# Keys read back from DRAM in four groups of four heads, each with a signal of its own, in place of four heads and twelve

## The chip, the cores and the metric

The kernel runs as one program on the 8 cores of a Trainium2 chip. The metric is the device time of the slowest core, in microseconds; smaller is better. The cores don't speak to each other: each writes its own part of the output, and four cores share one of the two batch entries.

## What is computed

Six residual layers on `x` (2 x 128 x 128), with a context of 2 x 2048 x 128. The change lies in the fourth.

```python
x = x + L0_xattn(layernorm(x), ctx)            # one head of 128, 2048 keys
x = x + L0_attn(layernorm(x))                  # decayed linear attention
x = x + L0_ffn(layernorm(x))                   # 8 experts, top 2
x = x + L1_xattn(layernorm(x), ctx, fside, mask)
x = x + L1_attn(layernorm(x))                  # causal self attention, one head
x = x + L1_ffn(layernorm(x))                   # soft mixture, 16 experts x 64 slots

def L1_xattn(query, key_in, group_prob, mask): # 16 heads of 8
    q = split_heads(query @ wq + wq_b)
    k = split_heads(key_in @ wk + wk_b)
    v = split_heads(key_in @ wv + wv_b)
    logits = q k^T / sqrt(8) + (1 - mask) * -1e9
    attn = softmax(logits) * group_prob
    return concat(attn v) @ wo + wo_b
```

All inputs and outputs are float32.

## The kernel before

Each engine has its own block of instructions, written out by hand in the order in which it runs them; engines meet only by semaphores (`wait_ge`, `then_inc`). Every core computes all 128 rows of its batch entry through all layers, and only at the end its own quarter of the output columns.

The sixteen heads of the fourth layer are 8 wide. To use TensorE at bf16 and still be exact to about float32, a key is split in three bf16 parts (`PARTS`) whose sum it is. The keys of all 2048 positions are computed once (`kp_psum`, in the first layer's shadow) as 128 rows of head and dimension by position, split by ScalarE and VectorE (`first_part`, `second_part`, `third_part`, `without_first`) into `k_parts`, and have then to be laid out anew: `keys` holds for each head 56 rows (8 of the third part, and 48 in which the first two parts of each row stand three times, once for each part of the query), for positions 0 to 1023 from partition 0 on and for 1024 to 2047 from partition 64 on. A change of partition goes through DRAM: SyncE writes `k_parts` to `k_dram` by six transfers (line 267), waits for all six (`k_saved`), and reads them back into `keys`, for a group of heads at a time, with eight transfers: for each of the two halves three of 16 rows (line 273) and one of 8 rows (line 275). One row of one head is 2 KB in a piece. The groups are heads 0 to 3 (`FIRST_HEADS = 4`), signal `keys_in0`, and heads 4 to 15, signal `keys_in1`. All of it goes over SyncE's one queue. Behind it in the same block stand the loads of the last layer's weights, `wu`, `wd`, `bd` and `wg` (lines 280 to 287), for which no data is missing by then, and after the last head's scores the biases (line 291), into the keys' own space.

Then comes the attention loop, one round for each head. TensorE: `scores(i)` (four products of 56 rows by 512 positions, line 1027), sixteen transposes of the exponentials of 128 x 128 in four quarters (`transpose_quarter`, line 1046), and 32 products with the values for a pair of heads, half of them in each round (`weigh_values`, line 1065). VectorE: `mask_scores` (line 720), which adds the mask to 128 x 2048 scores and takes the minimum, and two of the four quarters' products with `g_t` (`by_group`, line 730). ScalarE: the exponential of 128 x 2048 (line 432) and the copies of the two other quarters (line 441), which GpSimd multiplies (line 346). TensorE's order in a round is: three quarters of head i, scores of head i + 2, the fourth quarter, the values of the pair before. So `scores(i)` waits for `scores_masked` of the head before (there is one set of four banks for scores) and at head 4 for `keys_in1`.

`keep_busy` puts products on ones, which nobody reads, in places where TensorE would idle.

Of the kernel before, what the change touches and what calls it, by code (L numbers as in the profile page):

```python
# [25 lines left out]
HEADS, DH = 16, 8  # L26
PARTS = 3
# [13 lines left out]
CAUSAL = 1e30  # L41
FAR = 3e38
PAIRS_OF_HEADS = HEADS // 2
FIRST_HEADS = 4

QUERY_GROUPS = ((0,), (1, 2, 3), (4, 5, 6, 7), (8, 9, 10, 11), (12, 13, 14, 15))
QUERY_BANKS = (3, 4, 5, 6, 7)
# [37 lines left out]
var_ready rstd_ready xn_ready xnt_psum xnt_ready  # L85
fold_src fold_psum fold_ready qp_psum qp_ready row_psum
mask1_ready s0_psum s0_masked s0_args s0_exp pt0_psum pt0_ready pt0_late o0_psum o0_ready y0_psum
kp_psum kp_first kp_left kp_second k_parts k_saved keys_in0 keys_in1 vp_psum v_copied v_ready
decay_exp decay_one decay_log rw_psum rw_ready v0_psum v0_ready st_psum sm_ready ro_psum
h0_psum rl_psum logits_max router_exp gelu0_ready hw_ready ht_psum ht_first ht_ready f0_psum  # L90
q1_psum q_parts qr_psum queries_ready
# [28 lines left out]
def build(nc, a, out, k_dram):  # L120
    with ExitStack() as ctx:
# [3 lines left out]
        s = {name: ctx.enter_context(nc.semaphore(name)) for name in SIGNALS}  # L125
# [19 lines left out]
        k_parts = saved[:, :].bitcast(BF16).rearrange("p (r t) -> p r t", r=PARTS)  # L145
# [101 lines left out]
        @block.sync  # L247
        def _(sp):
            sp.dma_start(start[:, :], a["start"]).then_inc(s["start_in"], 16)
            sp.dma_start(first[:, :], a["first"]).then_inc(s["first_in"], 16)  # L250
            for half in range(2):
                at = slice(half * HALF, (half + 1) * HALF)
                sp.dma_start(ctx_t[:, at], a["ctx_t"][:, at]).then_inc(s[f"ctxt_in{half}"], 16)
                sp.dma_start(mask0[:, at].bitcast(I32), a["mask0"][:, at]).then_inc(s[f"mask0_in{half}"], 16)
            sp.dma_start(ctx_r, a["ctx_r"]).then_inc(s["ctxr_in"], 16)
            sp.dma_start(se[:, :, :], a["slots"]).then_inc(s["slots_in"], 16)
            sp.dma_start(second[:, :], a["second"]).then_inc(s["second_in"], 16)
            sp.dma_start(third[:, :], a["third"]).then_inc(s["third_in"], 16)
            sp.dma_start(mask1[:, :].bitcast(I32), a["mask1"]).then_inc(s["mask1_in"], 16)
            sp.dma_start(g_t[:, :, :], a["g_t"]).then_inc(s["g_in"], 16)  # L260


            for half in range(2):
                sp.wait_ge(s["k_parts"], 2 * half + 2)
                at = slice(half * HALF, (half + 1) * HALF)
                for p in range(PARTS):
                    sp.dma_start(by_head[half, :, p], k_parts[:, p, at]).then_inc(s["k_saved"], 16)
            sp.wait_ge(s["k_saved"], 16 * 2 * PARTS)
            for n, heads in enumerate((slice(0, FIRST_HEADS), slice(FIRST_HEADS, HEADS))):
                for tile in range(2):  # L270
                    row = TILE * tile
                    for r in range(PARTS):
                        sp.dma_start(keys[row + DH + r:row + ROWS:PARTS, heads, :],  # L273
                                     by_head[tile, heads, 0:2].rearrange("h p d t -> (p d) h t")).then_inc(s[f"keys_in{n}"], 16)
                    sp.dma_start(keys[row:row + DH, heads, :],  # L275
                                 by_head[tile, heads, 2].rearrange("h d t -> d h t")).then_inc(s[f"keys_in{n}"], 16)

            sp.wait_ge(s["s0_masked"], 4)
            sp.wait_ge(s["k_parts"], 4)
            sp.dma_start(wu, a["wu"]).then_inc(s["wu_in"], 16)  # L280
            sp.dma_start(wd, a["wd"]).then_inc(s["wd_in"], 16)
            sp.dma_start(bd, a["bd"]).then_inc(s["bd_in"], 16)

            sp.wait_ge(s["kp_psum"], 4)
            sp.wait_ge(s["vp_psum"], 4)
            sp.wait_ge(s["o0_psum"], 1)
            sp.dma_start(wg, a["wg"]).then_inc(s["wg_in"], 16)

            sp.wait_ge(s["scores_psum"], HEADS)
            for j in range(2):  # L290
                sp.dma_start(bias[j * SLOTS:(j + 1) * SLOTS], a["bgu"][j].unsqueeze(0).to_broadcast([SLOTS, PAIRS, 2, F1]))\
                  .then_inc(s["bias_in"], 16)
            sp.wait_ge(s["out_ready"], 1)
            sp.dma_start(out, y_out[:, :]).then_inc(s["out_saved"], 16)
            sp.wait_ge(s["out_saved"], 16)
# [576 lines left out]
        def _(pe):  # L872
# [139 lines left out]
            def scores(i):  # L1012

                if i == 0:
                    pe.wait_ge(s["keys_in0"], 16 * 2 * (PARTS + 1))
                    pe.wait_ge(s["v_copied"], 4)
                if i == FIRST_HEADS:
                    pe.wait_ge(s["keys_in1"], 16 * 2 * (PARTS + 1))
                for n, heads in enumerate(QUERY_GROUPS):
                    if i == heads[0]:  # L1020
                        pe.wait_ge(s["queries_ready"], n + 1)
                if i:
                    pe.wait_ge(s["scores_masked"], i)
                for half in range(2):
                    for tile in range(2):
                        rows = slice(TILE * tile, TILE * tile + ROWS)
                        ins = mm(ps[:, 2 * tile + half, :], queries[rows, i, :], keys[rows, i, half * 512:(half + 1) * 512],  # L1027
                                 start=True, stop=True)
                ins.then_inc(s["scores_psum"], 1)
# [49 lines left out]
            spread_queries(0)  # L1079
            spread_queries(1)  # L1080
            scores(0)
            for n in range(2, 5):
                spread_queries(n)
            scores(1)
            pe.wait_ge(s["queries_ready"], 4)
            keep_busy("first exponentials", 6)
            for i in range(HEADS):
                for n in range(3):
                    transpose_quarter(i, n)
                if i % 2 == 0 and i >= 4:  # L1090
                    gather_heads(i // 2 - 2)
                if i + 2 < HEADS:
                    scores(i + 2)
                transpose_quarter(i, 3)
                if i >= 2:
                    weigh_values(i // 2 - 1, i % 2)
# [221 lines left out]
```

## Time and profile before

| | us |
|---|---|
| median of 3 runs | 164.08 |
| lowest and highest | 162.9, 164.49 |
| the profiled execution | 163.63 |
| its span on the slowest core (core 7) | 161.4 |
| spans of all cores | 156.6 to 161.4 |
| TensorE busy, of the span | 138.4 (86%) |
| VectorE busy | 110.8 (69%) |
| ScalarE busy | 89.2 (55%) |
| GpSimd busy | 54.8 (34%) |

The span is the time from the first to the last instruction of a core. A chain of waits is followed back from the last instruction; its shares say on what the end hung. Idle time before an instruction stands in square brackets with what ended it. The granted clock (PEclk) is a share of TensorE's full 2.4 GHz.

### The profile page before, as it was taken

Reading aid. Unit: us, or ns where it says so; the run is one execution under the profiler, and the core shown is the slowest. Engines: PE = TensorE matmul, PEld = TensorE weight load, DVE = VectorE, ACT = ScalarE, POOL = GpSimd, SP = SyncE. Lnnn points to the kernel's source line nnn. Section 1 sums busy time; section 2 is a strip of 40 time slices with the busy share of each in tenths; the row PEclk is TensorE's granted clock in tenths of the full one; section 3 lists DMA queues with packets and bytes.
Section 4 is the critical chain, followed back from the end, with each engine's and each line's share of the span. In section 5 each row is a group of like instructions: output and inputs, shape, how many; then the busy total and the mean of one; then the engine's idle time right before and its main releaser. Section 6 shows DMA issues by size and latency. Waiting matters only on the chain.

```text
span 161.4 us, 2872 instructions; the slowest of 8 cores (156.6 to 161.4 us)
## 1 busy us (share of the span) xinstructions
PE 138.4 (86%) x1088; PEld 94.2 (58%) x1088; DVE 110.9 (69%) x248; ACT 89.3 (55%) x147; POOL 54.8 (34%) x63
## 2 busy tenths in 40 slices
PE   7689797559689985199999999999998868999994
PEld 7543397448557853046666656666766757455553
DVE  1345568765665889057999999999664445798862
ACT  3440687817414769245887989898910312564340
POOL 5500000210119465333467676766694110000000
PEclk9969889995975599858999999999999997799997
DMA  7899998665899999799200000000796000000000
GB/s 134 170 374 294 324 339 311 220 196 132 181 147 160 137 173 131 224 408 335 93 0 4 0 0 0 6 2 0 154 236 138 0 0 0 0 0 4 0 2 4
DMA packets 5501, 20.31 MB, mean 126 GB/s; under 512 B 752, under 2 KB 1008, under 8 KB 4720
## 3 DMA queue, kind: packets, MB, share of 16 engines
q1 hardware_dynamic: 5488, 20.13, 50.1%
q8 instruction: 8, 0.13, 0.3%
q14 instruction: 5, 0.04, 0.1%
HBM read 18.54 MB, written 1.59 MB: 125 GB/s over the span
## 4 chain that ended last, share of the span: by engine, by line
PE 50%; DMA 22%; SPq 8%; DVE 7%; issue 6%; ACT 3%; POOL 1%; POOLq 0%; DVEq 0%
PE ps L1046 18%; DMA keys_space<-k_dram 13%; PE ps L1065 10%; DMA early<-in_mask 7%; SPq L273 5%; PE ps L1027 4%; PE ps L1161 4%; DMA k_dram<-saved 2%; PE ps L1143 2%; PE ps L1170 2%; PE ps L1138 2%; PE ps L1181 2%; SPq L275 1%; DVE lg L584 1%; PE ps L1212 1%
## 5 line engine op out<-in xcount | busy, mean ns | idle before, releaser
L346 POOL TENSOR_TENSOR weighted<-pc,g_t 128x512 f32<-128x512 f32 x30 | 37.8, 1280 | 27.6 <-ACT pc L441 27.6
L720 DVE CUSTOM_DVE_ANT_0 lg<-ps,mask 128x2048 f32<-128x2048 f32 x16 | 36.7, 2291 | 10.2 <-PE ps L1027 9.8
L1046 PE MATMUL ps<-start,lg 128*128 128x128 f32 x256 | 37.3, 294 | 0.9 <-ACT lg L432 0.9
L1046 PEld LDWEIGHTS ps<-start,lg 128*128 128x128 f32 x256 | 29.8, 149 | 13.6 <-issue 8.9
L432 ACT ACTIVATE lg<-lg,cols 128x2048 f32<-128x2048 f32 x16 | 32.1, 2007 | 8.5 <-DVE cols L720 8.5
L730 DVE TENSOR_TENSOR weighted<-ps,g_t 128x512 f32<-128x512 f32 x34 | 21.9, 684 | 3.5 <-PE ps L1046 3.5
L441 ACT ACTIVATE pc<-ps 128x512 f32<-128x512 f32 x30 | 16.3, 583 | 6.0 <-PE ps L1046 5.9
L310 POOL TENSOR_TENSOR rstd<-ve,minus_half 128x1 f32<-128x1 f32 x6 | 3.7, 613 | 43.5 <-DVE ve L535 43.5
L1065 PE MATMUL ps<-weighted,v 128*32 128x256 f32 x256 | 17.6, 400 | 0.0
L1027 PE MATMUL ps<-keys_space,queries 56*128 56x512 bf16 x64 | 11.1, 431 | 5.1 <-DMA keys_space<-k_dram 4.6
L883 PE MATMUL ps<-ones 128*128 128x128 f32 x80 | 14.0, 326 | 1.0 <-POOL ones L312 1.0
L883 PEld LDWEIGHTS ps<-ones 128*128 128x128 f32 x80 | 12.7, 239 | 1.8 <-POOL ones L312 1.0
L1065 PEld LDWEIGHTS ps<-weighted,v 128*32 128x32 f32 x256 | 7.1, 112 | 5.9 <-issue 2.6
L373 ACT ACTIVATE lg<-lg,cols 128x512 f32<-128x512 f32 x4 | 3.2, 803 | 7.6 <-DVE cols L594 7.6
L427 ACT ACTIVATE queries<-ps 128x512 bf16<-128x512 f32 (+2 forms) x5 | 2.6, 510 | 7.8 <-PE ps L1008 7.8
L1027 PEld LDWEIGHTS ps<-keys_space,queries 56*128 56x128 bf16 x64 | 1.9, 97 | 8.1 <-DMA keys_space<-k_dram 4.8
L502 ACT ACTIVATE weighted<-ps 128x256 f32<-128x256 f32 x8 | 3.1, 382 | 5.6 <-PE ps L1170 5.6
L878 PE MATMUL ps<-start,xn 128*128 128x128 f32 x6 | 2.0, 328 | 4.6 <-DVE xn L539 4.6
L906 PE MATMUL ps<-context,t 128*128 128x512 f32 x8 | 5.3, 822 | 0.5 <-DMA context<-in_ctx_t 0.5
L1008 PE MATMUL ps<-q_split,spread 32*128 32x128 bf16 x48 | 4.8, 303 | 0.5 <-DVE q_split L695 0.3
L1161 PE MATMUL ps<-context,lg 128*64 128x256 f32 x32 | 5.1, 395 | 0.0
L1008 PEld LDWEIGHTS ps<-q_split,spread 32*128 32x128 bf16 x48 | 4.0, 137 | 1.8 <-issue 1.1
(236 smaller groups left out, 211.3 us busy)
## 6 DMA issues: line engine op xcount, KB each, us to landing
keys_space<-k_dram SPq DMA_DIRECT2D x6, 384.0 KB
early<-in_wu SPq DMA_DIRECT2D x1, 2048.0 KB, 25.3
context<-in_wg SPq DMA_DIRECT2D x1, 2048.0 KB, 31.8
keys_space<-in_bgu SPq DMA_DIRECT2D x2, 1024.0 KB, 10.9
k_dram<-saved SPq DMA_DIRECT2D x6, 256.0 KB, 3.3
context<-in_ctx_t SPq DMA_DIRECT2D x2, 512.0 KB, 8.4
early<-in_mask SPq DMA_DIRECT2D x2, 512.0 KB, 9.8
context<-in_ctx_r SPq DMA_DIRECT2D x1, 1024.0 KB, 12.7
```

Of the source, the lines that this page charges most:

```text
L273: sp.dma_start(keys[row + DH + r:row + ROWS:PARTS, heads, :], by_head[tile, heads, 0:2].rearrange("h p d t -> (p d) h t")).then_inc(s[f"ke ...
L346: pool.tensor_tensor(weights[i // 2 % 2][:, 4 * q:4 * q + 4, i % 2, :], pc[:, n % COPIES, :].rearrange("p (c n) -> p c n", c=4), g_t[:, 4 ...
L432: act.activation(ring[i % 3], ring[i % 3], ACT.Exp, bias=mn[:, i % 3:i % 3 + 1], scale=-1.0, accum_out=den1[:, i:i + 1]).then_inc(s["exp_r ...
L441: act.activation(pc[:, n % COPIES, :], ps[:, BANK[i, q], :], ACT.Copy).then_inc(s["pt_copied"], 1)
L720: dve.tensor_tensor_reduce(ring[i % 3], ps[:, 0:4, :].rearrange("p a n -> p (a n)"), mask1[:, :], 1.0, FAR, ALU.add, ALU.min, mn[:, i % 3: ...
L730: dve.tensor_tensor(weights[i // 2 % 2][:, 4 * q:4 * q + 4, i % 2, :], ps[:, BANK[i, q], :].rearrange("p (c n) -> p c n", c=4), g_t[:, 4 * ...
L883: mm(ps[:, bank, 0:128], ones[:, :], ones[:, :], start=True, stop=True)
L1008: ins = mm(ps[:, QUERY_BANKS[n], j * N:(j + 1) * N], spread[rows, r, j, :], q_split[rows, r, :], start=(r == 0), stop=(r == PARTS - 1))
L1027: ins = mm(ps[:, 2 * tile + half, :], queries[rows, i, :], keys[rows, i, half * 512:(half + 1) * 512], start=True, stop=True)
L1046: ins = tp(ps[:, bank, n * 128:(n + 1) * 128], ring[i % 3][:, c * 128:(c + 1) * 128], ident)
L1065: ins = mm(ps[32 * j:32 * j + 32, VALUE_BANKS[g], 0:256], v[:, c, 32 * (i // 4):32 * (i // 4) + 32], weights[g % 2][:, c, :, :].rearrange( ...
L1161: ins = mm(ps[64 * j:64 * j + 64, bank + p % 2, 0:F1], slots_t[:, 2 * p + j, :], weight[:, 2 * p + j, :], start=True, stop=True)
```

## The change

The two groups become four of four heads. Each has its own semaphore, and TensorE waits for it at the group's first head. The transfers of a group are the same eight as before, of four heads each. The order on the queue is kept: heads ascending, the weights' loads behind all keys.

```diff
-FIRST_HEADS = 4
+KEY_GROUPS = ((0, 1, 2, 3), (4, 5, 6, 7), (8, 9, 10, 11), (12, 13, 14, 15))
...
-kp_psum kp_first kp_left kp_second k_parts k_saved keys_in0 keys_in1 vp_psum v_copied v_ready
+kp_psum kp_first kp_left kp_second k_parts k_saved keys_in0 keys_in1 keys_in2 keys_in3 vp_psum v_copied v_ready
...
-            for n, heads in enumerate((slice(0, FIRST_HEADS), slice(FIRST_HEADS, HEADS))):
+            for n, group in enumerate(KEY_GROUPS):
+                heads = slice(group[0], group[-1] + 1)
                 for tile in range(2):
                     row = TILE * tile
                     for r in range(PARTS):
...
                 if i == 0:
-                    pe.wait_ge(s["keys_in0"], 16 * 2 * (PARTS + 1))
                     pe.wait_ge(s["v_copied"], 4)
-                if i == FIRST_HEADS:
-                    pe.wait_ge(s["keys_in1"], 16 * 2 * (PARTS + 1))
+                for n, heads in enumerate(KEY_GROUPS):
+                    if i == heads[0]:
+                        pe.wait_ge(s[f"keys_in{n}"], 16 * 2 * (PARTS + 1))
```

## Rows read from the trace of the kernel before

**Rows 1.** The table of cores: span and mean granted clock of each.
```profile
core 2: 159.2 us, clock 0.928
core 3: 161.4 us, clock 0.901
...
core 6: 156.6 us, clock 0.918
core 7: 161.4 us, clock 0.905
```

**Rows 2.** The chain that ended last on core 7: start us, us, what.
```profile
36.32 0.62 SPq L273
...
41.40 0.55 SPq L273
...
47.43 21.52 DMA keys_space<-k_dram
...
142.81 1.08 PE ps L1161 x8
```

**Rows 3.** Timeline of core 7: start us, us, instruction [idle before <-what ended it].
```profile
49.09 0.83 PE L1027 MATMUL ps<-keys_space,queries 56*128 56x512 bf16 x4
...
61.00 2.28 DVE L720 CUSTOM_DVE_ANT_0 lg<-ps,mask 128x2048 f32<-128x2048 f32 x1
...
62.07 1.63 PE L1046 MATMUL ps<-start,lg 128*128 128x128 f32 x12 [0.84 <-ACT lg L432]
...
68.99 1.03 PE L1027 MATMUL ps<-keys_space,queries 56*128 56x512 bf16 x4 [5.30 <-DMA keys_space<-k_dram]
...
74.49 0.60 PE L1027 MATMUL ps<-keys_space,queries 56*128 56x512 bf16 x4
...
111.43 0.60 PE L1027 MATMUL ps<-keys_space,queries 56*128 56x512 bf16 x4
```

**Rows 4.** Timelines, scores alone: heads 4, 5 of cores 2, 3; 4, 5, 15 of 6.
```profile
66.84 0.61 PE L1027 MATMUL ps<-keys_space,queries 56*128 56x512 bf16 x4 [3.25 <-DMA keys_space<-k_dram]
...
71.99 0.61 PE L1027 MATMUL ps<-keys_space,queries 56*128 56x512 bf16 x4
...
68.11 1.03 PE L1027 MATMUL ps<-keys_space,queries 56*128 56x512 bf16 x4 [4.59 <-DMA keys_space<-k_dram]
...
74.42 0.61 PE L1027 MATMUL ps<-keys_space,queries 56*128 56x512 bf16 x4
...
67.73 0.61 PE L1027 MATMUL ps<-keys_space,queries 56*128 56x512 bf16 x4 [2.72 <-DMA keys_space<-k_dram]
...
71.31 0.61 PE L1027 MATMUL ps<-keys_space,queries 56*128 56x512 bf16 x4
...
108.27 0.60 PE L1027 MATMUL ps<-keys_space,queries 56*128 56x512 bf16 x4
```

**Rows 5.** Windows of core 7: stretch, length, engines busy, PEclk, DMA share, GB/s.
```profile
36.30:52.00 15.70, 13.68 (x92) 10.67 (x93) 9.76 (x41) 5.99 (x11) 3.03 (x3) 0.72 0.84 154
...
36.30:69.00 32.70, 24.18 (x161) 17.97 (x161) 20.61 (x55) 17.79 (x26) 13.12 (x9) 0.76 0.96 152
...
57.00:61.00 4.00, 3.65 (x28) 2.25 (x28) 3.99 (x6) 3.48 (x5) 1.95 (x2) 1.00 1.07 152
...
63.70:69.00 5.30, 0.01 (x2) 0.01 (x2) 0.79 (x2) 2.20 (x3) 2.65 (x3) 0.76 0.91 167
...
69.00:72.00 3.00, 3.00 (x20) 1.37 (x24) 1.93 (x1) 0.60 (x1) 0.21 (x1) 0.50 1.02 418
```

**Rows 6.** Timeline of core 7, SyncE's queue: the issues of two weight loads.
```profile
48.74 0.37 SPq L280 DMA_DIRECT2D early<-in_wu  x1
...
50.17 0.36 SPq L287 DMA_DIRECT2D context<-in_wg  x1
```

**Rows 7.** DMA issues of core 7: number, KB each, median us from issue to landing.
```profile
early<-in_wu SPq DMA_DIRECT2D x1, 2048.0 KB, 24.9
context<-in_wg SPq DMA_DIRECT2D x1, 2048.0 KB, 31.2
```

## The prediction

> **What bounds the kernel now.** I read the table of cores first, because the metric is the slowest of the eight. Two cores share the end, 3 and 7, at 161.4 us; core 2 ends at 159.2 and core 6 at 156.6 [rows 1]. The page describes core 7. Its execution took 163.63 us, so 2.2 us lie outside the span.
>
> Then I read the chain of work that ended last. Its longest single piece, 21.52 us or 13.3% of the span, stands against a transfer, `keys_space<-k_dram` [rows 2]. In order of time: once the split keys are written to DRAM, SyncE's queue starts to issue reads at 36.32, the second group's first read is issued at 41.40 and its last at 47.43, and TensorE is released at 47.43 + 21.52 = 68.95. That this is a stall and not only a long arrow is seen in the timeline of TensorE and VectorE around it [rows 3]: VectorE finishes masking head 3 at 61.00 + 2.28 = 63.28, TensorE ends its transposes of head 2 at 62.07 + 1.63 = 63.70, and the next instruction, the scores of head 4, starts at 68.99 after 5.30 us of idleness that a transfer ended. Head 4 is the first of the twelve heads behind `keys_in1`. It waits until all twelve have landed, though it needs one.
>
> The attention loop is then in balance. From head 5 (74.49) to head 15 (111.43) are ten heads in 36.94 us, 3.69 each [rows 3]. Where nothing disturbs it, head 5 follows head 4 after 71.31 - 67.73 = 3.58 us (core 6) [rows 4]. The loop has no slack in which a later start is caught up, so what head 4 loses the end loses.
>
> **Term 1, the wait at head 4.** With four groups head 4 needs heads 4 to 7 only, 896 KB. When do they land? A group of four heads is a third of the second group of today, and its reads follow the first group's directly. From 41.40 to 68.95 the queue brought three groups' worth, 9.2 us for each, so heads 4 to 7 land at about 50.6. From the other side: the first group had landed when head 0's scores ran at 49.09 without a wait for a transfer [rows 3], so 8 small reads take at most 49.1 - 36.3 = 12.8 us, and the second group lands by 41.4 + 12.8 = 54.2. A third way, by bytes: 154 GB/s for 15.7 us are 2.42 MB by 52.0, and groups 0 and 1 together are 1.84 MB [rows 5]. Not all of the 16 engines' queues are equally long, since weights were already moving while keys were missing (152 GB/s x 32.7 us are 4.97 MB by 69.0, and the keys are 3.67 MB) [rows 5]; half of the longest queue is 36.3 + 32.7 / 2 = 52.7. I take 53, with 50.6 and 54.2 as ends. TensorE wants the group at 63.7. The wait goes whole, with 9 us to spare, and a gain above it is excluded, for TensorE has to do head 2's transposes first.
>
> What is late next? Heads 8 to 11 are wanted at 63.7 + 3.58 + 3 x 3.69 = 78.4 and heads 12 to 15 at 93.1. At 12.8 us per group, the upper bound, they land at 67.0 and 79.8. Nothing is late. With head 4 at 63.7 the next limit is the loop's own 3.69 us.
>
> The value of term 1 is not the same on each core. Idle before head 4's scores: 5.30 on core 7, 4.59 on core 3, 3.25 on core 2, 2.72 on core 6 [rows 3, 4].
>
> **Term 2, the slow restart.** After the wait the granted clock is 0.50 in the stretch from 69 to 72 us, the lower of TensorE's two levels, 1.2 GHz; in the 5.3 us before it TensorE did 0.01 us of work, and from 57 to 61, with scores, masks and transposes under way, it is 1.00 [rows 5]. So head 4 to head 5 takes 74.49 - 68.99 = 5.50 us on core 7 and 74.42 - 68.11 = 6.31 on core 3, 5.15 on core 2. On core 6, which waited least, it takes 71.31 - 67.73 = 3.58 with scores of 0.61 us, full speed [rows 4]. What lies above 3.58 is the restart: 1.92 on core 7, 2.73 on core 3, 1.57 on core 2, nothing on core 6. It goes with the wait, if the clock is then as it was from 57 to 63.7. That is the less certain term: the whole or nothing of it.
>
> **The sum.** Core 7: 161.4 - 5.30 - 1.92 = 154.2. Core 3: 161.4 - 4.59 - 2.73 = 154.1. Core 2: 159.2 - 3.25 - 1.57 = 154.4. Core 6: 156.6 - 2.72 = 153.9. The gain on the two slowest, 7.2 and 7.3, is not the gain of the kernel, as core 2 becomes the last. Core 6 also ends its loop last (head 15 at 108.27 - 2.72 = 105.55), and its rest takes 156.6 - 108.27 = 48.3 us where core 7's takes 161.4 - 111.43 = 50.0; this 1.7 us falls to one core or another with the clock's low stretches. Were it to fall to core 6, the span would be 155.5. Between 154.4 and 155.5 I take 154.8. With 2.2 us outside it is 157.0. The profiled execution lies 0.45 us under the median of the three runs, 164.08, so half of that is added: 157.3.
>
> **Edits that cost nothing, and what covers them.** Reads go from 16 to 32, of 128 and 64 KB each; the bytes and the 2 KB rows are the same. The first eight are issued as before, in 41.40 - 36.32 = 5.1 us [rows 2]. The other 24 take 15.2 us at that pace, 22 at the pace of the later ones (eight between 41.40 and 48.74, where `wu` is issued) [rows 2, 6], in place of 7.3. SyncE does nothing else then; queued behind them are the loads of `wu`, `wd`, `bd` and `wg`, which go out 8 to 14.7 us later. `wu` lands at 48.74 + 24.9 = 73.6 and `wg` at 50.17 + 31.2 = 81.4 now [rows 6, 7]; at worst, the last at 96.1. They are wanted at 142.81 - 7.2 = 135.6 [rows 2], 40 us of cover; without it each microsecond would count in full. The biases' load waits for head 15's scores, as before, and these come some 7 us earlier. Two waits more on TensorE (heads 8 and 12) are for counts reached 11 and 13 us earlier even at the slow bound; queued behind are the transposes, and VectorE waits for those. The order of head 0's two waits is changed, both long satisfied. ScalarE, VectorE and GpSimd get no instruction more.
>
> **Rivals.** *Only the wait goes.* The clock may be low for a stretch elsewhere once the loop has moved. For it: cores in the same program have 0.90 to 0.93 as their mean [rows 1]. Against: from 57 us on, busy as it then is, TensorE keeps 1.00. Core 7 then ends at 156.1, core 3 at 156.8, and the time is 156.8 + 2.2 + 0.2 = 159.2.
>
> *A read costs by its number.* Eight reads cost F + B, F whatever they carry and B for each group of four heads. The rows allow F + 3B = 27.55 and F + B up to 12.8, thus F up to 5.4, and even then no group is late, as worked out above. For a wait to come back at head 12, F + B must be above (93.1 - 41.4) / 3 = 17.2 us, which the first group's row excludes unless the reads behave otherwise when many are queued. At 18.4, half way to the point from which it decides for a slower kernel (below), the fourth group would land at 96.6, head 12 would wait 3.5 us, and the time would be 160.8. By the Trainium skill's page "DMA: Bandwidth & Descriptors", section "Anatomy of one DMA — SWDGE (gpsimd) path", a transfer takes about 2.0 us fixed plus its bytes at 436 GB/s; eight reads one after another would be 18.1 us by that (an estimate from the page), the wait at head 12 2.6 us and the time 159.9, and the trace's bound of 12.8 us speaks against it.
>
> *Slower than before.* The same mechanism, stronger: head 12's scores now start at 111.43 - 3 x 3.69 = 100.4. The change loses once the fourth group lands later than that, from F + B = 19.7 us on. If a read's time did not depend on its size at all (27.55 for each eight), the fourth group would land at 124, 23.6 us late, and the time be 187. The place would be the wait of TensorE at heads 8 and 12.
>
> *It does not do what it says.* The second group lands no earlier than all, since 16 engines work through the reads out of order: 164 us, no change. Against it: the first group lands 20 us ahead of the second on the same queue.
>
> **Chances.** Both terms go, near 157.3: 0.74. Only the wait: 0.15. A wait back at head 12, about 161: 0.04. No change: 0.03. Slower: 0.02. 0.02 is left for a faster loop than any sum here. The range is the first two with their scatter: below, 153.9 + 2.2 = 156.1 less the 1.2 us by which the fastest of the three runs lies under the median, 155.0; above, 159.2 with 0.8 for the same scatter 160.0. Within 1% is about what a measurement of this kernel can tell from no change. Faster by over 1%: 0.95, the same: 0.03, slower: 0.02.
>
> **What would show it.** In the profile after, TensorE has no idleness ended by `keys_space<-k_dram` at head 4; scores of head 4 start at 63.5 to 64 on core 7 and at 65.0 on core 6, with 0.6 us for the four products and a granted clock of 1.00 from 62 to 72; heads 4 and 5 are 3.6 apart; the last scores start near 104.2; the load of `wu` is issued at 57 to 63 us and lands before 97; the cores lie between 152 and 155.5. The step of term 1 is wrong if a wait for keys remains at heads 4, 8 or 12; term 2 is wrong if the clock is at 0.50 within the loop. The forecast is wrong as a whole if reads of four heads, many in a row, move far fewer bytes per microsecond than the 150 GB/s of today.

## The result and the profile after

| | before | after |
|---|---|---|
| median of 4 runs, us | 163.49 | 156.36 |
| lowest and highest | 162.84, 164.49 | 155.8, 157.99 |
| the profiled execution | 163.63 | 156.57 |
| its slowest core | 161.4 (core 7) | 154.5 (core 6) |
| TensorE busy, us (share of the span) | 138.4 (86%) | 135.4 (88%) |

The ratio is 0.9547, with an interval of 0.9468 to 0.9627. The kernel is faster by 7.1 us; 157.3 was forecast, with a range of 155.0 to 160.0. The profiles of two experiments below, `busy_through_wait` and `groups_of_two`, are of slow executions, and are read from cores of the die with the higher clock.

The table of cores after, which answers to [rows 1]: core, span, mean granted clock.

```profile
core 0: 152.1 us, clock 0.921
core 1: 149.6 us, clock 0.988
core 2: 151.4 us, clock 0.943
core 3: 149.6 us, clock 0.977
core 4: 152.6 us, clock 0.944
core 5: 150.1 us, clock 0.977
core 6: 154.5 us, clock 0.934
core 7: 152.2 us, clock 0.966
```

The chain that ended last, by engine, from the page of after:

```profile
PE 62%; DVE 10%; DMA 8%; ACT 8%; issue 8%; SPq 1%; POOL 1%; POOLq 0%; DVEq 0%
```

The piece of 21.52 us against `keys_space<-k_dram` [rows 2] is gone; the 8% of transfers that are left are the first loads. Next the scores on TensorE, heads 4 and 5 and the last of core 7, then the same of core 6. They answer to [rows 3, 4]. The columns are start, duration, and in brackets, where there is one, the idle time before.

```profile
63.33 0.61 PE L1028 MATMUL ps<-keys_space,queries 56*128 56x512 bf16 x4
66.91 0.60 PE L1028 MATMUL ps<-keys_space,queries 56*128 56x512 bf16 x4
...
103.85 0.61 PE L1028 MATMUL ps<-keys_space,queries 56*128 56x512 bf16 x4
```

```profile
63.99 0.61 PE L1028 MATMUL ps<-keys_space,queries 56*128 56x512 bf16 x4
...
67.57 0.60 PE L1028 MATMUL ps<-keys_space,queries 56*128 56x512 bf16 x4
...
104.51 0.60 PE L1028 MATMUL ps<-keys_space,queries 56*128 56x512 bf16 x4
```

No bracket stands at head 4, and heads 4 and 5 are 3.58 us apart on both cores. The same holds for the other six (3.58 or 3.59). The windows of core 7 after, which answer to [rows 5] (columns as there), with one more, from 41.40 to 58:

```profile
36.30:52.00 15.70, 11.97 (x102) 9.12 (x104) 10.63 (x44) 6.76 (x13) 3.49 (x3) 0.93 0.72 155
36.30:69.00 32.70, 27.64 (x220) 19.28 (x220) 26.08 (x62) 20.95 (x31) 14.40 (x10) 0.90 0.79 204
41.40:58.00 16.60, 14.42 (x113) 10.86 (x112) 11.94 (x36) 9.07 (x14) 6.87 (x5) 0.79 0.79 169
63.70:69.00 5.30, 5.30 (x60) 3.08 (x56) 5.30 (x6) 4.96 (x8) 3.63 (x3) 1.00 1.01 360
69.00:72.00 3.00, 3.00 (x30) 2.20 (x30) 2.83 (x6) 2.88 (x6) 2.52 (x2) 1.00 1.05 318
```

From 63.7 to 69 TensorE is busy for the whole 5.30 us where it did 0.01 before, and from 69 to 72 the granted clock is 1.00 where it was 0.50. So both terms of the forecast are seen. The row that the forecast did not expect is the second: 204 GB/s against 152 over the same 32.7 us. The third has a counterpart in the kernel before, the same stretch of the same core:

```profile
41.40:58.00 16.60, 14.57 (x110) 10.85 (x108) 11.47 (x35) 7.99 (x11) 6.84 (x4) 0.76 1.03 152
```

Before, the 16 DMA engines were busy without a pause (share 1.03) and moved 152 GB/s; after, 0.79 busy, they moved 169. GB/s divided by the share is what the engines would move if they were exactly full, called a full share from here on: 152 / 1.03 = 148 GB/s before and 169 / 0.79 = 214 after (141 to 149 before and 208 to 222 after over the eight cores). The rows, of 2 KB each, and what they hold are the same. What differs is the number of heads in a read, and with it how often the reads change from one half of the partitions to the other; in this window before, weights move as well.

The kernel before has both kinds of read in one trace. On core 7, first while reads of four heads are under way, then while those of twelve are:

```profile
38.00:42.00 4.00, 3.95 (x18) 3.22 (x16) 1.47 (x8) 2.53 (x6) 0.00 (x0) 0.50 0.73 181
46.00:50.00 4.00, 3.18 (x26) 2.00 (x27) 2.78 (x18) 0.77 (x2) 0.48 (x1) 0.92 1.07 154
```

That is 248 GB/s for a full share, then 144. The queue is longer in the second stretch as well, so this alone does not say which of the two slows it. But the drop stood in the trace from which the forecast was made.

SyncE's queue on core 6 after (start, duration, instruction), two of the first reads, the last one and two weights' loads:

```profile
36.36 1.90 SPq L274 DMA_DIRECT2D keys_space<-k_dram  x3
...
41.26 1.83 SPq L274 DMA_DIRECT2D keys_space<-k_dram  x3
...
55.62 0.48 SPq L276 DMA_DIRECT2D keys_space<-k_dram  x1
56.22 0.37 SPq L281 DMA_DIRECT2D early<-in_wu  x1
57.65 0.64 SPq L288 DMA_DIRECT2D context<-in_wg  x1
```

The issues of DMAs on core 6 after (size of one, median from issue to landing), then on the same core before the issue of `wu` and the same two medians:

```profile
early<-in_wu SPq DMA_DIRECT2D x1, 2048.0 KB, 9.3
context<-in_wg SPq DMA_DIRECT2D x1, 2048.0 KB, 16.0
```

```profile
47.34 0.37 SPq L280 DMA_DIRECT2D early<-in_wu  x1
...
early<-in_wu SPq DMA_DIRECT2D x1, 2048.0 KB, 25.0
context<-in_wg SPq DMA_DIRECT2D x1, 2048.0 KB, 31.2
```

`wu` is issued 8.9 us later than before, yet lands at 56.22 + 9.3 = 65.5 where it landed at 47.34 + 25.0 = 72.3, and `wg` lands at 57.65 + 16.0 = 73.7 where it landed at 80.0. On core 7 both land 4.9 us sooner than before (68.7 and 76.5, against the 73.6 and 81.4 of [rows 6, 7]). Not only the groups came sooner: the weights behind them did too.

### The profile page after: what moved, and what is told of

It is laid out like the page before. It is cut to its first block, busy times and chain, and to the rows that moved or that the text cites. A ratio compares the mean times of both kernels' runs of the same rounds, so it can differ in the third digit from the quotient of the medians.

```text
span 154.5 us, 2888 instructions; the slowest of 8 cores (149.6 to 154.5 us)
## 1 busy us (share of the span) xinstructions
PE 135.4 (88%) x1088; PEld 91.7 (59%) x1088; DVE 110.6 (72%) x248; ACT 88.6 (57%) x147; POOL 54.7 (35%) x63
## 4 chain that ended last, share of the span: by engine, by line
PE 62%; DVE 10%; DMA 8%; ACT 8%; issue 8%; SPq 1%; POOL 1%; POOLq 0%; DVEq 0%
PE ps L1047 20%; PE ps L1066 10%; DMA early<-in_mask 8%; PE ps L1028 6%; PE ps L1162 4%; PE ps L1009 2%; PE ps L960 2%; ACT lg L374 2%; PE ps L1139 2%; PE ps L1171 2%; PE ps L1144 2%; PE ps L1182 2%; PE ps L884 2%; DVE lg L721 1%; DVE lg L585 1%
## 5 line engine op out<-in xcount | busy, mean ns | idle before, releaser
L1047 PE MATMUL ps<-start,lg 128*128 128x128 f32 x256 | 35.5, 283 | 1.2 <-ACT lg L433 1.2
L1047 PEld LDWEIGHTS ps<-start,lg 128*128 128x128 f32 x256 | 28.1, 143 | 13.2 <-issue 7.1
L1066 PE MATMUL ps<-weighted,v 128*32 128x256 f32 x256 | 16.7, 384 | 0.0
L1028 PE MATMUL ps<-keys_space,queries 56*128 56x512 bf16 x64 | 10.3, 401 | 0.0
L912 PE MATMUL ps<-context,first 128*128 128x512 f32 x8 | 4.2, 619 | 1.8 <-DVE cols L585 1.8
L960 PEld LDWEIGHTS ps<-second,context 128*128 128x128 f32 x32 | 4.8, 228 | 1.0 <-issue 1.0
L577 DVE TENSOR_SCALAR early<-early 128x512 f32<-128x512 int32 (+1 forms) x3 | 1.5, 515 | 5.4 <-DMA early<-in_mask 5.4
```

The source lines that it names most:

```text
L960: ins = mm(ps[:, q, n * 128:(n + 1) * 128], ctx_t[:, t:t + 128], w["wv1"], start=True, stop=True)
L1047: ins = tp(ps[:, bank, n * 128:(n + 1) * 128], ring[i % 3][:, c * 128:(c + 1) * 128], ident)
L1066: ins = mm(ps[32 * j:32 * j + 32, VALUE_BANKS[g], 0:256], v[:, c, 32 * (i // 4):32 * (i // 4) + 32], weights[g % 2][:, c, :, :].rearrange( ...
```

## The experiments

The forecast holds two claims of cause. One is that the signals free head 4: the queue brings the keys as before, a group of four each 9.2 us, and head 4 need only stop waiting for the rest. The other is that the slow restart goes with the wait. The first rival, formed from the rows above, is that the shorter reads bring the keys sooner, all of them. A second is that the weights' loads, now issued later, no longer take the engines from the keys.

**Shorter reads without new signals.** The change's 32 reads, but those of heads 4 to 15 count on one semaphore, and head 4 waits for all of them, as before.

```diff
-  ...then_inc(s[f"keys_in{n}"], 16)
+  ...then_inc(s[f"keys_in{min(n, 1)}"], 16)
...
+  if i == 0:
+      pe.wait_ge(s["keys_in0"], 16 * 2 * (PARTS + 1))
+  if i == 4:
+      pe.wait_ge(s["keys_in1"], 3 * 16 * 2 * (PARTS + 1))
```

> The reads are those of the change, in groups of four heads, but heads 4 to 15 share one signal, as before: head 4 waits for all of them. Theory A, that the gain is the finer signal and the reads land as before (the last at 68.9 us): head 4 waits until 68.9 again, ratio to before 0.99 to 1.01. Rival B, that in the changed kernel all small reads have landed by about 61 us (its load of wu, queued behind them, lands at about 65 where it landed at 73.6): head 4 starts at 61 to 64 without a wait, ratio 0.95 to 0.96 as with the whole change, and the four signals are worth nothing by themselves.

155.57 us against 163.43, ratio 0.952 (0.9438 to 0.9603): the whole gain. The longest wait at head 4 is on core 1, in TensorE's timeline:

```profile
60.98 0.60 PE L1029 MATMUL ps<-keys_space,queries 56*128 56x512 bf16 x4 [0.16 <-DMA keys_space<-k_dram]
```

So on this core all twelve heads have landed by 60.98, and on the seven others before head 4 wants them (61.03 to 63.23). The new signals, by which the forecast explained term 1, are worth nothing here; the size of the reads is worth all of it.

**The weights' loads after the keys.** Reads and signals of the kernel before; SyncE waits for the second group before it issues `wu`.

```diff
+            sp.wait_ge(s["keys_in1"], 16 * 2 * (PARTS + 1))
             sp.wait_ge(s["s0_masked"], 4)
```

> The kernel before, with its groups of four and twelve heads, but SyncE waits for the last key before it issues the loads of wu, wd, bd and wg. Theory C, that the weights queued behind the keys slow them from the 58th us on, when 16 KB pieces move beside the last 2 KB pieces: keys land at 60 to 62, no wait at head 4, ratio 0.95 to 0.96. Rival D, that reads of twelve heads are slow by themselves: the last lands at 66 to 69 still, ratio 0.99 to 1.01.

Ratio 0.9788 (0.9622 to 0.9954): about half of the gain, though the interval allows anything from a tenth to four fifths of it. The landings tell more. SyncE's issue of `wu` dates the last key: 63.07 to 64.81 on the eight cores; before, head 4's scores, which wait for it, start at 66.56 to 68.99. That lies between the two theories. Core 3, the slowest: SyncE's queue, head 4 on TensorE, and the window.

```profile
64.37 0.37 SPq L281 DMA_DIRECT2D early<-in_wu  x1
...
64.40 0.91 PE L1028 MATMUL ps<-keys_space,queries 56*128 56x512 bf16 x4 [2.59 <-DMA keys_space<-k_dram]
...
41.40:58.00 16.60, 14.30 (x113) 10.72 (x111) 12.91 (x36) 7.66 (x12) 7.69 (x5) 0.79 1.05 145
...
60.00:62.00 2.00, 1.62 (x12) 1.26 (x12) 2.00 (x4) 1.66 (x5) 1.30 (x2) 1.00 0.52 80
```

With no weights on the queue the engines are as busy (1.05) and move as little (145 GB/s, 138 for a full share; 135 to 147 over the eight cores). So loads behind the keys delay the last key, but they are not why a full share moves 148 and not 214. The last row shows something else: keys are still missing, and yet the engines are used only by half. The share is 0.52 to 0.53 from 58 to 62 on this core, and about 0.5 to 0.6 for 3 to 4 us near the end on every core. The long reads come to their end unevenly, and half of the engines' time for 4 us is some 2 us of later landing (an estimate from these shares).

**The weights' loads between the first group and the rest**, in the changed kernel.

```diff
             for n, group in enumerate(KEY_GROUPS):
+                if n == 1:
+                    ... the loads of wu, wd, bd and wg, with their waits
```

> The change, but the loads of wu, wd, bd and wg (4.97 MB with the scales) are issued after the first group's reads and ahead of the second's. Theory of bytes, each at its own rate: 12.4 us of weights at 400 GB/s, then heads 4 to 7: they land at 41.4 + 12.4 + 5 to 9 = 59 to 63, head 4 waits 0 to 1 us, ratio 0.955 to 0.965. Theory of the mixture (2 KB pieces slow while large pieces move in the same queues, and the large pieces slow too, 110 to 165 GB/s in all): 6 MB take over 30 us, heads 4 to 7 land at 70 or later, ratio 0.99 to 1.03.

162.02 us, ratio 0.9925 (0.9872 to 0.9977). On core 3, the slowest, head 4 waits again:

```profile
67.51 1.03 PE L1028 MATMUL ps<-keys_space,queries 56*128 56x512 bf16 x4 [6.02 <-DMA keys_space<-k_dram]
```

Put ahead, the weights' 4,736 KB take back all but 1.2 us of the gain. So where the weights stand in the queue counts; the change left them behind the keys.

**TensorE kept busy through the wait**, on the kernel before, to measure term 2 alone: products on ones, which nobody reads, ahead of head 4's scores; first 14, then 22.

```diff
+ "keys": 14                               # then 22, in BUSY
+                if i + 2 == FIRST_HEADS:
+                    keep_busy("keys", 6)
```

> The kernel before, with 14 products on ones (3.6 us at full clock) on TensorE ahead of the scores of head 4, inside the wait for keys_in1. The wait's end stays where it is, so only the low clock after it can go. Theory of two terms: on the cores that waited longest heads 4 and 5 come 3.6 to 4 us apart in place of 5.5 to 6.3, their spans fall by 1.9 to 2.7, the slowest core is at about 159.5, ratio 0.985 to 0.99. Rival, that the idle alone costs and the low clock is hidden: ratio 0.998 to 1.005.

Its four times run from 159.85 to 164.95 us and can't be told from those of the kernel before (163.43), so the trace has to tell. Cores 4 and then 6, heads 4 and 5:

```profile
67.79 0.69 PE L1027 MATMUL ps<-keys_space,queries 56*128 56x512 bf16 x4 [3.26 <-DMA keys_space<-k_dram]
...
72.90 0.61 PE L1027 MATMUL ps<-keys_space,queries 56*128 56x512 bf16 x4
```

```profile
66.54 0.60 PE L1027 MATMUL ps<-keys_space,queries 56*128 56x512 bf16 x4 [0.79 <-DMA keys_space<-k_dram]
...
70.13 0.61 PE L1027 MATMUL ps<-keys_space,queries 56*128 56x512 bf16 x4
```

Fourteen products end before the keys are there. Core 4 idles for another 3.26 us and takes 5.11 to head 5, core 6 idles for 0.79 and takes 3.59. The filler did not cover the wait, so the price of the slow restart stays unmeasured here.

> The kernel before with 22 products on ones (5.6 us at full clock) inside the wait at head 4, so that TensorE idles for little or none of it; the wait's end is as before, some cores may start head 4 up to 0.5 us later. With 14 products the cores still idle for 2.4 us or more fell to the low clock afterwards (heads 4 to 5 in 5.15 us), those idle for 1.4 or less did not (3.58). Theory of two terms: now heads 4 and 5 are 3.6 apart on nearly every core, the kernel gains 1.6 to 2.7 us less the delay, ratio 0.985 to 0.995. Rival, that the low clock costs nothing by itself: ratio 0.998 to 1.005.

With 22 products: 161.28 us against 162.82, ratio 0.9896 (0.986 to 0.9932), or 1.7 us (1.1 to 2.3). Heads 4 and 5 are 3.58 or 3.59 us apart on all eight cores. The slowest, core 4: the added products, heads 4 and 5, and two windows.

```profile
63.86 5.08 PE L883 MATMUL ps<-ones 128*128 128x128 f32 x44
68.87 0.60 PE L1027 MATMUL ps<-keys_space,queries 56*128 56x512 bf16 x4
...
72.45 0.61 PE L1027 MATMUL ps<-keys_space,queries 56*128 56x512 bf16 x4
```

```profile
64.00:69.00 5.00, 5.00 (x47) 4.86 (x47) 0.81 (x2) 2.23 (x3) 2.69 (x3) 1.00 0.88 273
69.00:72.00 3.00, 3.00 (x33) 1.85 (x30) 2.48 (x3) 0.75 (x2) 1.23 (x1) 1.00 1.01 407
```

The wait stays and the clock stays at 1.00. This is term 2 by itself, and rather more than 1.7 than less: on six of the eight cores no wait for keys is left between the filler and head 4, so that the filler may have kept head 4 back a little (it starts at 65.8 to 68.9, against 66.6 to 69.0 before).

**The change again, and one with more filler.** On another chip, the changed kernel once more, and the changed kernel with three more products in one place and one more in another ahead of the loop, where the clock is low in both kernels (0.69 from 46 to 57 us on core 6 after).

```diff
-... "queries' rows": 5, "query parts": 3, ...
+... "queries' rows": 8, "query parts": 4, ...
```

> The changed kernel as it is, on the same chip as the runs beside it: ratio 0.950 to 0.960.

> The change, with 8 products on ones in place of 5 beside the queries' rows and 4 in place of 3 beside the query parts, to fill the 1.1 us in which TensorE idles there. In the changed kernel every core has the low clock for 3.4 to 10.2 us from about 46 to 50 us on. Theory, that fuller queues ahead of it keep the clock up: it gains 0.5 to 2 us over the change, ratio 0.940 to 0.952. Rival, that VectorE sets the pace of the first heads or that the products only delay the transposes behind them: same as the change or up to 0.8 us slower, ratio 0.952 to 0.962.

155.86 us against 162.82, ratio 0.9579 (0.9539 to 0.9619), and 155.81, ratio 0.9594 (0.9522 to 0.9666). The gain repeats; more filler adds nothing that can be measured, and no version here is clearly faster than the change.

**Other sizes of the reads.** All sixteen heads in one group (8 reads), and two heads in each of eight groups (64 reads).

```diff
-KEY_GROUPS = ((0, 1, 2, 3), (4, 5, 6, 7), (8, 9, 10, 11), (12, 13, 14, 15))
+KEY_GROUPS = (tuple(range(HEADS)),)                           # one_group_of_sixteen
+KEY_GROUPS = tuple((i, i + 1) for i in range(0, HEADS, 2))    # groups_of_two
```

> The change with one group: eight reads of sixteen heads, one signal, which head 0 waits for. Theory, that long reads in long queues land late (12-head reads beside weights at 66 to 69 us, without weights at 63 to 65, 4-head reads at 59 to 61): head 0 starts at 64 to 69 in place of 46 to 49.5, 16 to 20 us later, and the time is 172 to 176. Rival, that size does not matter and all keys land at about 60: head 0 at 60, time 167 to 169.

One execution: 180.72 us, more than the 172 to 176 expected. Core 1, the slowest, head 0 and the window:

```profile
74.13 1.04 PE L1028 MATMUL ps<-keys_space,queries 56*128 56x512 bf16 x4 [25.64 <-DMA keys_space<-k_dram]
...
41.40:58.00 16.60, 4.97 (x40) 3.93 (x39) 5.16 (x27) 2.38 (x5) 6.80 (x4) 0.75 1.08 133
```

Here the whole of the keys has landed at 74.13, and at 69.4 to 71.9 on the other cores, 8 to 13 us later than the 61 of reads of four heads; weights queue behind the reads here as well. A full share would move 133 / 1.08 = 123 GB/s (122 to 127 over the eight cores).

> Eight groups of two heads, 64 reads of 64 and 32 KB, a signal each. If the last landing is set by the pace of issue (about 0.62 us for each read), groups come 5 us apart: heads 4 and 5 land at about 53, the last two at about 77, the load of wu goes out near 76. No head waits (heads 14 and 15 are wanted near 100), ratio as with the change, 0.950 to 0.960. If a read's cost were to grow with their number in the queue, a wait for keys would show at a late head and the ratio be over 0.965.

157.22 us, ratio 0.9608 (0.956 to 0.9655): as fast as the change, within the intervals. Core 3, its first reads, the weights' load behind the last, and the window:

```profile
35.55 1.88 SPq L274 DMA_DIRECT2D keys_space<-k_dram  x3
...
77.10 0.37 SPq L281 DMA_DIRECT2D early<-in_wu  x1
...
41.40:58.00 16.60, 14.63 (x105) 10.56 (x105) 11.68 (x34) 7.62 (x13) 7.50 (x5) 0.69 0.36 91
```

The 64 reads take (77.10 - 35.55) / 64 = 0.65 us each to issue, and the engines are busy for a third of the time. Eight reads of two heads are 0.459 MB in 5.2 us, 88 GB/s, which is the 91 measured: the limit is now the issue. No core waits for keys at any head, though the last reads go out only at 73 to 77. Here, unlike in the change, the separate signals carry the result: head 4 wants its keys at 60 to 65, and with one signal would have to wait until after 73 (worked out, not run).

**Why long reads are slow: three runs.** A long queue could be the cause. So 12-head reads with the weights after them, and SyncE waits for the first four before it issues the last four:

```diff
                 for tile in range(2):
+                    if n == 1 and tile == 1:
+                        sp.wait_ge(s["keys_in1"], 16 * (PARTS + 1))
...
+            sp.wait_ge(s["keys_in1"], 16 * 2 * (PARTS + 1))
```

> As with weights_after_keys (groups of four and twelve, weights only after the last key), and SyncE also waits for the first four of the eight 12-head reads before it issues the last four. The bytes and the size of the reads are the same, the queues are half as long at most. Theory Q, that long queues slow each 2 KB piece: despite 2 us of pause the last key lands no later than with weights_after_keys (63.1 to 64.8 us), ratio 0.955 to 0.98. Rival, that 12-head reads are slow by their form, whatever is queued: the pause adds 2 us, the last key lands at 65 to 67, ratio 0.985 to 1.0.

165.53 us, ratio 1.0144 (1.0073 to 1.0216), slower. Core 3:

```profile
69.52 1.03 PE L1030 MATMUL ps<-keys_space,queries 56*128 56x512 bf16 x4 [7.88 <-DMA keys_space<-k_dram]
...
41.40:58.00 16.60, 14.13 (x111) 10.32 (x109) 12.94 (x36) 7.75 (x13) 7.72 (x5) 0.79 0.74 111
```

A full share moves 111 / 0.74 = 150 GB/s, about as before, and the last key lands at 68.1 to 69.5, some 5 us later than without the pause. So halving the queue does not help. But the pause does not empty it: long reads one at a time were not run. Nor does the end of the landing decide it. On core 3 the last read went out by 57.6, and from 66 to 68 us, with little left in the queue, 50 GB/s at a share of 0.50 are 100 for a full share; but in `weights_after_keys` the same core moved 116 at 0.53 from 58 to 60, which are 219. The other two runs are on the order: all reads of a group go first to one half of the partitions, then to the other, so that a long group keeps writing to one half for longer. Here the halves take turns, once with the weights after the keys and once with them right behind, as before:

```diff
-                for tile in range(2):
-                    row = TILE * tile
-                    for r in range(PARTS):
+                for r in range(PARTS):
+                    for tile in range(2):
+                        row = TILE * tile
```

> As weights_after_keys (groups of four and twelve heads, weights after the last key), with the two halves of the positions in turn: reads of partitions 0 to 55 and of 64 to 119 alternate, where before the four of one half came first. Theory S, that 12-head reads are slow because only one half's partitions (and rows of k_dram) are in use for some 10 us at a time, while 4-head reads of both halves are in flight together (holding one half back, in long_reads_short_queue, made it slower): the last key lands at 58 to 61 us, no wait at head 4, ratio 0.953 to 0.965. Rival, that the long read itself is slow: 63 to 65 us as in weights_after_keys, waits of 0.9 to 3 us on most cores, ratio 0.97 to 0.99.

> The kernel before with the two halves in turn, and the weights' loads directly behind the keys, as before. By theory S the last key lands at 60 to 63 us in place of 66 to 69, waits at head 4 are at most 1 us, ratio 0.955 to 0.97. By the rival nothing changes: ratio 0.995 to 1.005.

158.68 us, ratio 0.9742 (0.9655 to 0.983), and 160.68 us, ratio 0.9796 (0.9699 to 0.9894). In the first, the last key is there at 60.1 to 65.8 on the eight cores, against 63.1 to 64.8 with later weights alone, and against the 58 to 61 expected. Core 3, with 63.28, and its window:

```profile
41.40:58.00 16.60, 14.25 (x112) 10.64 (x112) 12.58 (x34) 8.03 (x13) 7.32 (x5) 0.79 0.98 153
```

156 GB/s for a full share (138 to 190 over the eight cores), against 138 with the order of before and 214 in the change. Turns help, by 3.3 us alone (1.7 to 5.0), and explain a part; turns and later weights together give 4.2 (2.8 to 5.6), and of the change's 6.9 us some 2.7 are left that neither gives.

## Why the prediction was right, and where it was not

**The wait at head 4 goes: right.** No core has it. Head 4's scores start at 63.33 on core 7, where 63.5 to 64 was said, and at 63.99 on core 6, where 65.0 was said. In the runs where `change_again` and `busy_whole_wait` share the kernel before, term 2 alone gives 1.7 of 6.9 us (1 - 0.9579 of 162.82), so that about 5.2, or a little less, are left for term 1. It was 5.30 on core 7, but 2.72 to 6.18 over the eight cores, so the agreement with that one core is in part luck.

**Term 2, whole or nothing: whole.** The forecast put 1.57 to 2.73 us on the cores that lost it; `busy_whole_wait` measured 1.7 on the kernel. The rival in which only the wait goes, 159.2, falls, since the clock is 1.00 from 62 to 72 on all eight cores.

**The step that failed is the landing.** "The queue brought three groups' worth, 9.2 us for each" took the speed of long reads for that of the queue. In the change the 32 reads of core 6 go out in 56.22 - 36.36 = 19.86 us, 0.62 each, a group of eight every 5.0. A group is 0.918 MB, so that is 185 GB/s, and the window of core 6 shows 188, with engines that are not full (0.86):

```profile
41.40:58.00 16.60, 14.58 (x110) 11.00 (x108) 11.10 (x35) 7.65 (x11) 6.84 (x4) 0.75 0.86 188
```

Core 7, whose `wu` goes out at 58.45 after a first read at 37.45, comes to 175 by the same sum, and to 169 in its window. So the bytes of the change keep step with SyncE's issue, where before the engines' speed on long reads set the pace. All keys are there by about 61, as the one core that waits in `small_reads_one_signal` dates them (by 63.2 at the latest on the others), where by the forecast's 9.2 us the last group lands at 41.4 + 3 x 9.2 = 69.0, and by its upper bound at 79.8. For head 4 it made no difference whether 4 heads came by 53 or 12 by 61, which is why the size came out right. That is luck as far as the landing goes: separate signals would have been enough (`groups_of_two` has no wait with keys that land after 73), but the gain does not hang on them. The version with one signal for twelve heads, which by the forecast's landings is no change, gains all.

**The weights: right that they cost nothing, wrong in their times.** `wu` goes out at 56.22 on core 6, a little ahead of the 57 to 63 given, and at 58.45 on core 7. It lands at 65.5 and 68.7 on the two cores, `wg` at 73.7 and 76.5. The forecast let `wg` land at 96.1 "at worst"; both come 5 to 7 us earlier than on the same cores before.

**A read costs by its number: it does, at a lower price than would hurt.** What a read costs by its number is its issue, 0.62 us in the change and 0.65 with 64 of them, so 5.0 us for each eight against the 17.2 from which it would have hurt. The Trainium skill's page "DMA: Bandwidth & Descriptors", section "Anatomy of one DMA — SWDGE (gpsimd) path", gives GpSimd's transfers some 2.0 us fixed. One after another, the 64 reads of `groups_of_two` would be 128 us by that fixed part alone (an estimate from this page of the Trainium skill). On SyncE's queue they were issued in 41.5 us, and no head waited for one. The Trainium skill's same page, section "Bandwidth", from transfers to 128 partitions issued by GpSimd, advises to batch to 1 MiB and more. For these reads of 16 partitions in rows of 2 KB, issued by SyncE, a full share moved more the shorter the read: 253 GB/s with 64 KB a read (91 / 0.36), 214 with 128 KB, 138 to 148 with 384 KB, 123 with 512 KB. What was really moved is another matter, since short reads leave the engines idle: 91, 169, 145 to 152 and 133 GB/s in the same windows. There 128 KB is best. The 64 KB reads, held by the issue, are slowest, and so far the runs agree with this rule of the Trainium skill; above 128 KB they do not.

**The sum by cores.** Core 6 ended last, with the long end of 154.5 - 104.51 = 50.0 us, as the sum had allowed for; core 7 had the short one, 152.2 - 103.85 = 48.35. Before, five of the eight cores had the long end, about 50; after, core 6 alone. The slowest core has it in both, so the time of the kernel does not show this, but the gains of single cores do: 9.2 us on core 7, 2.1 on core 6. The kernel's span, 154.5, lies 0.3 under the 154.8 taken. But cores 1, 2, 3 and 5 ended at 149.6 to 151.4, under the 152 given as the lowest. On core 3 the granted clock ahead of the loop was 0.90 from 36 to 50 us, where it was 0.76 before:

```profile
36.00:50.00 14.00, 11.00 (x100) 8.29 (x98) 9.31 (x38) 7.13 (x12) 4.08 (x3) 0.90 0.78 172
```

The kernel of before has such cores too. In `busy_through_wait`, whose program is the same up to head 4, head 3's scores start at 56.1 to 61.1 on the eight cores, in the change at 57.0 to 60.4, so the start of the loop scatters at least as much without the change. Whether the change shifts it as well was not tested.

**What stays open.** Why a DMA engine takes longer for the same bytes when a read holds twelve heads and not four. Halving the queue did not help, and the order of the halves explains only a part. Long reads issued one at a time would settle what the length of the queue does; they were not run.

## What to carry to other kernels

When many DMAs on one queue feed a wait, look at two rates in the same window: bytes moved for each full share of engine time, and the pace of the issue. If the engines are full and the bytes few, try shorter reads, until the issue becomes the limit; a new signal is worth something only for data that lands after it is wanted. A wait that TensorE idles through can also cost the clock behind it (here it did on seven of eight cores), and filler shows how much before the wait itself is mended.

## What the runs showed of the hardware

- The speed of a full share of the 16 engines fell with the size of a read, as listed above, with the same 2 KB rows; the forecast took it to be the same for every size. Over the eight cores of each run the ranges do not overlap: 253 to 276 GB/s with 64 KB (`groups_of_two`), 208 to 222 with 128 (the change), 135 to 147 with 384 (`weights_after_keys`), 122 to 127 with 512 (`one_group_of_sixteen`).
- SyncE mostly needed 0.48 to 0.65 us for a read. With the long ones it was held up more: three of the kernel before took 3.48 us, where three of the change mostly took 1.8 to 1.9 and at most 2.85. The row, on core 7 of before:

```profile
43.91 3.48 SPq L273 DMA_DIRECT2D keys_space<-k_dram  x3
```

- Loads queued behind others slow those in front: the last of the long reads came at 66.6 to 69.0 us with the weights right behind, at 63.1 to 64.8 with them held back.
